# Two windowed transformer stacks: masks written by ScalarE instead of TensorE, a new order of all queues, and a one-column multiplication

## The chip, the cores and the metric

The kernel runs on the 8 cores of one Trainium2 chip. The cores don't talk to each other: four share a batch row, and each computes its own run of 214 to 382 tokens with the tokens ahead of it that it needs. The metric is the device time of the slowest core in microseconds. Runs of the kernel before gave 1022.71 (median of 3, 1022.51 to 1082.32).

## The reference

The input is x, 2 x 1024 tokens of 128 features. The reference computes

```
x = x + 0.5 * stack(layernorm(x));  x = x + attention(layernorm(x));  x = x + 0.5 * stack(layernorm(x))

stack: for each of 6 layers
  t = shift(x)                 # the upper 64 features come from the token before; the first token gets 0
  q, k, v = split(t @ Wqkv)    # 16 heads of 64
  q, k = l2norm(q) * q_scale, l2norm(k) * k_scale, then rotary with per-position scales
  sim = 8 * q k^T, masked: a query sees its own and the 32 tokens before it, none before token 0
  x = softmax(sim) v @ Wo + x
  t = shift(x);  h = layernorm(t) * g + b
  x = ((h @ W1a + b1a) * gelu(h @ W1g + b1g)) @ W2 + b2 + x
```

The middle `attention` has 16 heads of 8 and a window of 32 too; the change touches there only two semaphores.

## The kernel before, in words

Tokens are worked on in tiles of 128 (`TILES` is 6). A later layer needs fewer of them, so the first stack works on 6, 5, 5, 5, 5, 4 tiles and the second on 4, 3, 3, 3, 3, 3: 49 tiles, of which two in the first stack need keys and values only. Function `stack` runs one stack as a software pipeline over `plan.steps`. Each engine has one list of calls for step i, written out by hand at the end of its block, and takes it strictly in that order. In step i it works on tile i (projections, norms, rotary), on tile i-1 (scores, softmax, values) and on tile i-2 (output projection and feed-forward). GpSimd's list is written with its indices one further back. The order of these five lists, and the semaphore waits at the head of each helper, set all timing; no planner runs in the kernel.

One tile's way, with the names of tiles in the trace and the lines where they are made. Halves 0 and 1 are heads 0 to 7 and 8 to 15.

- TensorE `project` (L550) writes q, k or v of one half to bank 0, 1 or 2, two instructions each. ScalarE squares q and k (`square_q` L753, `square_k` L760) and copies v out (`evac_v` L768). SP then moves v into windows (`move_v`, five transfers a half).
- VectorE `rotate_q`, `rotate_k` (L859, L861) write `straight` and `crossed`; `norm_q`, `norm_k` (L883, L891) sum the squares.
- GpSimd adds both (`add_q` L1035, `add_k` L1041), takes the reciprocal root of the sums in 12 small instructions (`root`, L114 to L136, for q and k of one half together), scales (`scale_q`, `scale_k`, L1053) into `f_qk`, and makes the next tile's rotary table (`fold`, L1029).
- TensorE turns them (`turn_q` L609, `turn_k` L618) into one of three rotating banks, ScalarE copies them out (`evac_q` L775, `evac_k` L785 in two instructions).
- TensorE `scores`: an identity matmul puts the mask (bf16, 128 x 512) into the bank of scores (L562), and 32 small matmuls add q k to it (L571). VectorE takes the maximum (`top_of` L898) and writes the scores less the maximum to `probs` (`lower` L906); ScalarE `exps` (L792, with a table load).
- TensorE `turn_probs` (L627), ScalarE `evac_p` (L798, `f_pT`), TensorE `times_v` (L642) in three parts, VectorE `normalise_output` (L917, L920, `f_o_tok`), TensorE `turn_output` (L653), ScalarE `evac_o` (L805, `f_oT`), TensorE `times_wo` (L665), VectorE `attention_residual` (L931, L932).
- Feed-forward: TensorE `ffn_tokens` (L675), VectorE `moments_of` (L950, L955), GpSimd `ln_root` (L1078 `f_lvare`, L1080 `f_rstd`), VectorE `normalise_tokens` (L966), TensorE `ffn_columns` (L685), ScalarE `evac_ffn_columns` (L816), TensorE `ffn_up` (L699), ScalarE `gelu` (L826, with a table load), VectorE `gated` (L975), TensorE `ffn_down` (L711), VectorE `ffn_residual` (L986, L987).

On some cores a sequence's first token lies inside the window of tokens, at its column 172 or 386. What lies before it must not be shifted into it, so where a group of tokens is an edge tile (1 or 3), `attention_residual` and `ffn_residual` end with a multiplication of the upper 64 rows of the whole tile by `keep`, which is 1 everywhere but 0 at the first token (L938 and L991, both operands in SBUF). All cores run the same program, so all do this.

Of the kernel before, what the change touches and what calls it, by code (L numbers as in the profile page):

```python
# [22 lines left out]
P = 128  # L23
# [47 lines left out]

EDGE_TILES = sorted({(z - 1) // P for z in FIRST_TOKENS} | {z // P for z in FIRST_TOKENS} | {(z + WINDOW - 1) // P for z in FIRST_TOKENS})

# [110 lines left out]
def layernorm_to_columns(nc, base, xT, ident, psum, name, first, scratch=None, sync=None, gpsimd=None, shifted=False, keep=None, scalar=None):  # L184


    with ExitStack() as ctx:  # L187
# [16 lines left out]
        def _(dve):  # L204
# [16 lines left out]
            for t in EDGE_TILES if keep is not None else []:  # L221
                if t >= first:
                    c = column(t) + 1
                    dve.wait_ge(evacuated, (t - first) // 2 + 1)
                    dve.tensor_tensor(xT[64:P, c:c + P], xT[64:P, c:c + P], keep[64:P, c - WINDOW:c - WINDOW + P], ALU.mult)

# [53 lines left out]
class Plan:  # L280
# [24 lines left out]
    def tenants_of_step(self, i):  # L305
# [14 lines left out]
            ("V1", i - 1),  # L320
            ("V2", i - 1),
            ("OT0", i - 1),
            ("QT0", i),
            ("OT1", i - 1),
# [33 lines left out]
    def group_at_edge(self, g):  # L358
        first, size = self.groups[g]
        return any(self.tile[first + k] in EDGE_TILES for k in range(size))  # L360

# [20 lines left out]
def stack(nc, dram, const, base, xT, psum, name, plan, kept, load_constants=None, constants_loaded=None, clear=None, clear_more=None):  # L382
# [3 lines left out]
    with ctx:  # L386
# [39 lines left out]
        q_squared, k_squared, v_evac, qT_done, kT_done = (sem(x) for x in ("q_squared", "k_squared", "v_evac", "qT_done", "kT_done"))  # L426
        exp_done, pT_done, oT_done, xnT_done, gate_done = (sem(x) for x in ("exp_done", "pT_done", "oT_done", "xnT_done", "gate_done"))

# [104 lines left out]
        def _(pe):  # L533
# [19 lines left out]
            def scores(i, g):  # L553
# [3 lines left out]
                if constants_loaded and plan.of_half(i, g) == 1:  # L557
                    constants_loaded(pe)
                wait(pe, lowered, plan.of_half(i, g) - 2)
                pe.wait_ge(qT_done, plan.of_half(i, g))  # L560
                pe.wait_ge(kT_done, plan.of_key_half(i, g))
                nc.tensor.matmul(s_bank(g), ident16[:], pair_masks[:, pair_mask_at(plan.tile[i], s)], start=True, stop=False, skip_group_check=True)  # L562
                for j in range(4 * g, 4 * g + 4):
# [150 lines left out]
            for i in plan.steps:  # L714
                project(i, "q", 0)
                times_wo(i - 2)
                scores(i - 1, 0)
                turn_k(i - 1, 1)
                ffn_tokens(i - 2)
                project(i, "k", 1)  # L720
                turn_q(i - 1, 1)
                project(i, "v", 0)
                ffn_columns(i - 2)
                scores(i - 1, 1)
                ffn_up(i - 2, 0)
                ffn_up(i - 2, 1)
                ffn_up(i - 2, 2)
                project(i, "q", 1)
                project(i, "v", 1)
                turn_probs(i - 1, 0)  # L730
# [4 lines left out]
                times_v(i - 1, 2)  # L735
                project(i + 1, "k", 0)
                turn_output(i - 1, 0)
                turn_q(i, 0)
                turn_output(i - 1, 1)
                turn_k(i, 0)  # L740

        @block.scalar
        def _(act):
# [34 lines left out]
            def evac_k(i, half):  # L778
# [7 lines left out]
                last.then_inc(kT_done, 1)  # L786

            def exps(i, g):
                if not plan.whole(i):
# [39 lines left out]
            for i in plan.steps:  # L829
                evac_v(i - 1, 1)  # L830
                square_q(i, 0)
# [4 lines left out]
                evac_ffn_columns(i - 2)  # L836
                gelu(i - 2, 0)
                evac_v(i, 0)
                gelu(i - 2, 1)
# [4 lines left out]
                evac_p(i - 1, 1)  # L844
                evac_o(i - 1, 0)
                evac_q(i, 0)
                evac_o(i - 1, 1)
# [4 lines left out]
        def _(dve):  # L852
# [70 lines left out]
            def attention_residual(i):  # L923
# [9 lines left out]
                if plan.group_at_edge(g):  # L933
                    last.then_inc(edge_x1, 1)
                    dve.wait_ge(edge_x1, plan.edges_before(g) + 1)
                    if constants_loaded and plan.group_layer(g) == 0:
                        constants_loaded(dve)
                    last = dve.tensor_tensor(moved, moved, keep[64:P, c + 1 - WINDOW:c + 1 - WINDOW + wide], ALU.mult)  # L938
                last.then_inc(x1_done, 1)
# [38 lines left out]
            def ffn_residual(i):  # L978
# [9 lines left out]
                if plan.group_at_edge(g):  # L988
                    last.then_inc(edge_x2, 1)
                    dve.wait_ge(edge_x2, plan.edges_before(g) + 1)  # L990
                    last = dve.tensor_tensor(moved, moved, keep[64:P, c + 1 - WINDOW:c + 1 - WINDOW + wide], ALU.mult)  # L991
                last.then_inc(x2_done, 1)

            for i in plan.steps:
                rotate_k(i, 0)
                norm_k(i, 0)
                attention_residual(i - 2)
                top_of(i - 1, 0)
                moments_of(i - 2)
                lower(i - 1, 0)  # L1000
                normalise_tokens(i - 2)
                norm_q(i, 0)
                rotate_q(i, 0)
                rotate_k(i, 1)
                top_of(i - 1, 1)
                gated(i - 2, 0)
                gated(i - 2, 1)
                lower(i - 1, 1)
                gated(i - 2, 2)
                norm_k(i, 1)  # L1010
                ffn_residual(i - 2)
# [3 lines left out]
                normalise_output(i - 1, 2)  # L1015
                rotate_q(i, 1)

        @block.gpsimd
        def _(pool):
# [62 lines left out]
            if constants_loaded:  # L1082
                constants_loaded(pool, tables_only=True)
            for i in plan.steps:
                scale_q(i - 2, 0)
                root(i - 2, 1)
                add_q(i - 2, 1)
                scale_k(i - 2, 1)
                scale_q(i - 2, 1)
                fold(i)  # L1090
                ln_root(i - 3)
                add_k(i - 1, 0)
                root(i - 1, 0)
                add_k(i - 1, 1)
                add_q(i - 1, 0)
                scale_k(i - 1, 0)


def window_attention(nc, dram, const, base, xT, psum):
# [8 lines left out]
    with ctx:  # L1108
# [18 lines left out]
        s_full, max_done, exp_done = sem("s_full"), sem("max_done"), sem("exp_done")  # L1127
        rec_done, lowered, ones_done = sem("rec_done"), sem("lowered"), sem("ones_done")
# [4 lines left out]
        k_zeroed = sem("k_zeroed")  # L1133
        block = ctx.enter_context(nc.Block())
# [126 lines left out]
        def _(act):  # L1261
            def evac_group(g):
# [4 lines left out]
                elif g == 1:  # L1267

                    act.wait_ge(k_zeroed, 1)
                    i = nc.scalar.activation(kTall[:, WINDOW:], bank[:, 0:COUNT * P], ACT.Copy)  # L1270
                else:
                    act.wait_ge(ones_done, 1)
                    into = v_win[:, 4 * (g - 2):4 * (g - 1), :].rearrange("p j (h x) -> p j h x", x=HX)[:, :, :, 0:HD]
# [42 lines left out]
        def _(dve):  # L1316
            dve.memset(kTall[:, 0:WINDOW], 0.0).then_inc(k_zeroed, 1)

# [52 lines left out]
        def _(pool):  # L1371
            pool.memset(v_win[:], 1.0).then_inc(ones_done, 1)
            for t in range(1, COUNT):
# [187 lines left out]
```

## Time and profile before

| what | value |
|---|---|
| runs | 1022.71 us median (1022.51 to 1082.32) |
| profiled execution | 1022.02 us; its span 1020.2 us on the slowest core (1015.9 to 1020.2 over the cores) |
| granted TensorE clock, mean over the span | 0.971 to 0.977 |
| TensorE, matmuls | 937.3 us busy, 92% |
| TensorE, weight loads | 663.3 us, 65% |
| VectorE | 768.5 us, 75% |
| ScalarE | 672.1 us, 66% |
| GpSimd | 780.1 us, 76% |

A busy TensorE is not a TensorE at its peak, since matmuls are pipelined and their ends are modelled. Of the other engines the short gaps between instructions that depend on each other are not busy time. The two stacks take about 40 to 580 us and 640 to 1015 us; the middle attention lies between them.

### The profile page before, as it was taken

The numbers are of one execution on the slowest core, as the hardware profiler recorded it, in microseconds if no ns is written. First come the engines' busy times: TensorE is split into PE (matmuls) and PEld (weight loads), VectorE is DVE, ScalarE is ACT, GpSimd is POOL, SyncE is SP. The second block draws the span as 40 slices with busy tenths as digits, with TensorE's granted clock in tenths as the row PEclk, the third lists the DMA queues.
The fourth block names the chain that finished last, engine by engine and source line by source line (L and its number), as shares of the span: only waits on it lengthen the run. The fifth ranks groups of instructions, "written<-read, shape, count | busy, mean of one in ns | idle before, by whom it ended". The sixth has DMA issues, their size and how long they took to land. (4 is left out here: it accounts for less than half of the span.)

```text
span 1020.2 us, 29599 instructions; the slowest of 8 cores (1015.9 to 1020.2 us)
## 1 busy us (share of the span) xinstructions
PE 937.3 (92%) x10554; PEld 663.3 (65%) x10554; DVE 768.5 (75%) x1665; ACT 672.1 (66%) x1197; POOL 780.1 (76%) x1715
## 2 busy tenths in 40 slices
PE   3799999999999999799998688599999999999986
PEld 1367676776767766467776566267777776776764
DVE  4578878878888887678887465578887878888773
ACT  5466767767668676576766333366777867777663
POOL 4888888888888888788887040588888888888870
PEclk9899999999999999999999889799999999999997
DMA  7621252414423243131222000722333434443220
GB/s 192 186 64 46 63 131 64 98 52 131 106 56 119 65 107 110 43 106 44 66 64 65 2 1 7 236 66 60 86 110 94 129 100 132 106 116 104 61 65 9
DMA packets 59912, 88.28 MB, mean 87 GB/s; under 512 B 10876, under 2 KB 30584, under 8 KB 58232
## 3 DMA queue, kind: packets, MB, share of 16 engines
q1 hardware_dynamic: 59768, 86.39, 31.3%
q8 instruction: 87, 1.43, 0.6%
q14 instruction: 57, 0.47, 0.2%
HBM read 36.10 MB, written 0.20 MB: 36 GB/s over the span
## 5 line engine op out<-in xcount | busy, mean ns | idle before, releaser
L550 PE MATMUL psum<-f_w_qkv,xT 128*128 128x512 f32 x580 | 304.6, 624 | 7.1 <-PEq L187 3.4
L1053 POOL TENSOR_TENSOR f_qk<-f_straight,f_rnorm 128x512 f32<-128x512 f32 x192 | 197.7, 1050 | 0.2
L859 DVE TENSOR_TENSOR f_straight<-psum,f_turn_tables 128x512 f32<-128x512 f32 x192 | 131.2, 684 | 85.7 <-ACT f_squares L760 85.6
L785 ACT ACTIVATE kT<-psum 64x512 f32<-64x512 f32 x196 | 116.4, 594 | 82.2 <-PE psum L618 81.1
L805 ACT ACTIVATE f_oT<-psum 128x512 f32<-128x512 f32 x94 | 56.4, 602 | 144.8 <-PE psum L653 144.8
L861 DVE TENSOR_TENSOR f_crossed<-psum,f_turn_tables 128x512 f32<-128x512 f32 x192 | 130.5, 680 | 0.0
L1041 POOL TENSOR_TENSOR f_straight<-f_straight,f_crossed 128x512 f32<-128x512 f32 x98 | 124.7, 1272 | 5.2 <-DVE f_crossed L861 5.2
L550 PEld LDWEIGHTS psum<-f_w_qkv,xT 128*128 128x128 f32 x580 | 94.3, 196 | 51.9 <-issue 39.7
L1035 POOL TENSOR_TENSOR f_straight<-f_straight,f_crossed 128x512 f32<-128x512 f32 x94 | 119.8, 1274 | 0.0
L665 PEld LDWEIGHTS psum<-f_oT,f_w_o 128*128 128x128 f32 x752 | 90.8, 192 | 23.9 <-issue 21.8
L642 PE MATMUL psum<-v_win,f_pT 128*32 128x130 f32 x3008 | 102.7, 275 | 2.6 <-DVE xT L991 1.6
L571 PE MATMUL psum<-kT,f_qT 128*32 128x128 f32 x3008 | 102.2, 277 | 0.0
L571 PEld LDWEIGHTS psum<-kT,f_qT 128*32 128x32 f32 x3008 | 76.9, 110 | 27.7 <-issue 27.6
L665 PE MATMUL psum<-f_oT,f_w_o 128*128 128x128 f32 x752 | 91.9, 275 | 2.6 <-issue 2.6
L642 PEld LDWEIGHTS psum<-v_win,f_pT 128*32 128x32 f32 x3008 | 78.7, 108 | 21.8 <-issue 14.4
L898 DVE TENSOR_REDUCE f_neg_top<-psum 128x8 f32<-128x512 f32 x94 | 64.5, 686 | 29.8 <-PE psum L571 29.3
L920 DVE TENSOR_TENSOR f_o_tok<-psum,f_rtotal 128x384 f32<-128x384 f32 x141 | 72.4, 513 | 14.6 <-DVE f_rtotal L917 0.5
L699 PE MATMUL psum<-f_xnT,f_w 128*128 128x128 f32 (+1 forms) x564 | 77.6, 289 | 1.8 <-ACT f_xnT L816 1.8
L699 PEld LDWEIGHTS psum<-f_xnT,f_w 128*128 128x128 f32 (+1 forms) x564 | 66.8, 184 | 11.2 <-issue 11.2
L609 PEld LDWEIGHTS psum<-ident,f_qk 128*128 128x128 f32 x376 | 46.0, 143 | 39.8 <-issue 29.0
L760 ACT ACTIVATE f_squares<-psum 128x512 f32<-128x512 f32 x98 | 59.4, 606 | 17.1 <-PE psum L550 16.2
L618 PE MATMUL psum<-ident,f_qk 128*128 128x128 f32 x392 | 64.8, 289 | 5.1 <-POOL f_qk L1053 5.1
(138 smaller groups left out, 1852.3 us busy)
## 6 DMA issues: line engine op xcount, KB each, us to landing
v_win<-v_tok SPq DMA_DIRECT2D x282, 130.0 KB, 2.4
f_w_qkv<-in_Wqkv SPq DMA_DIRECT2D x12, 1024.0 KB, 7.6
v_win<-v_tok SPq DMA_DIRECT2D x188, 65.0 KB, 2.0
f_w_qkv<-in_Wqkv SPq DMA_DIRECT2D x12, 512.0 KB, 8.7
f_w_o<-in_Wo SPq DMA_DIRECT2D x12, 512.0 KB, 5.6
f_w<-in_W SPq DMA_DIRECT2D x12, 341.0 KB
f_qk_scales<-in_qk_scales SPq DMA_DIRECT2D x12, 128.0 KB, 3.1
f_w<-in_W SPq DMA_DIRECT2D x12, 128.0 KB
```

The costliest lines, as they stand in the source:

```text
L550: nc.tensor.matmul(psum[:, "qkv".index(what), :], xT[:, column(t):column(t) + P], w_qkv[:, l % 2, at:at + 512], start=True, stop=True).the ...
L571: last = nc.tensor.matmul(s_bank(g)[rows, at:at + P], qT[:, j, rows], keys, start=False, stop=True, skip_group_check=True, tile_position=( ...
L642: last = nc.tensor.matmul(bank[rows, at:at + 2 * VALUES], pT[:, j, rows], v_win[:, i % 2, b, :, j * VALUES:(j + 1) * VALUES], start=True, ...
L665: last = nc.tensor.matmul(bank[:, 0:size * P], w_o[:, l % 2, j, :], oT[:, j, 0:size * P], start=(j == 0), stop=(j == 7))
L699: last = nc.tensor.matmul(bank[0:m, part * 2 * P:part * 2 * P + wide], w_1[:, l % 2, at:at + m], xnT[:, 0:wide], start=True, stop=True, sk ...
L785: last = nc.scalar.activation(kT[r, 4 * half:4 * half + 4, h2, at:at + P], bank[r], ACT.Copy)
L859: dve.tensor_tensor(by_head(straight[:, c, :]), by_head(bank), cos.unsqueeze(1).broadcast_to([P, 8, DHEAD]), ALU.mult)
L861: return dve.tensor_tensor(halves(crossed[:, c, :]), halves(bank)[:, :, ::-1, :], sines, ALU.mult)
L920: dve.tensor_tensor(by_head(o_tok[:])[:, heads, :], bank[:, :, 0:DHEAD], spread(rtotal[:, heads], [P, 2 * (end - first), DHEAD]), ALU.mult ...
L1035: pool.tensor_tensor(straight[:, 2 * half, :], straight[:, 2 * half, :], crossed[:, 2 * half, :], ALU.add).then_inc(q_added, 1)
L1041: pool.tensor_tensor(straight[:, 2 * half + 1, :], straight[:, 2 * half + 1, :], crossed[:, 2 * half + 1, :], ALU.add).then_inc(k_added, 1)
L1053: return pool.tensor_tensor(by_head(qk[:, c, :]), by_head(straight[:, c, :]), spread(rnorm[:, at:at + 8], [P, 8, DHEAD]), ALU.mult)
```

## The change

1. **Masks.** In `scores` the identity matmul stays only for the first whole tile of a stack. For all others ScalarE's new helper `mask` copies the mask from its bf16 tile into the bank of scores, as soon as `lower` of the previous tile has read that bank, and the 32 small matmuls add to what they find (`start=False` as before). TensorE waits for the new semaphore `masked` instead of `lowered`.
2. **Order.** The lists of TensorE, ScalarE, VectorE and GpSimd are put in another order; the order of the rotating banks follows TensorE's.
3. **keep.** The multiplication covers only the column of the first token in that tile (64 x 1 instead of 64 x 128). It is done in the same tiles, 1 and 3, at the same places, with the same semaphores.
4. In the middle attention two semaphores for two clears become one that counts to 2.

```
 # plan, order of tenants of the rotating banks
             ("V2", i - 1),
+            ("QT0", i),
             ("OT0", i - 1),
-            ("QT0", i),
             ("OT1", i - 1),
 # TensorE, scores(i, g)
-                wait(pe, lowered, plan.of_half(i, g) - 2)
                 pe.wait_ge(qT_done, plan.of_half(i, g))
                 pe.wait_ge(kT_done, plan.of_key_half(i, g))
-                nc.tensor.matmul(s_bank(g), ident16[:], pair_masks[:, pair_mask_at(plan.tile[i], s)], start=True, stop=False, skip_group_check=True)
+                if plan.of_half(i, g) <= 2:
+                    nc.tensor.matmul(s_bank(g), ident16[:], pair_masks[:, pair_mask_at(plan.tile[i], s)], start=True, stop=False, skip_group_check=True)
+                else:
+                    pe.wait_ge(masked, plan.of_half(i, g) - 2)
 # TensorE, list of a step
                 project(i, "q", 1)
+                turn_probs(i - 1, 0)
                 project(i, "v", 1)
-                turn_probs(i - 1, 0)
                 ffn_down(i - 2)
 ...
                 times_v(i - 1, 2)
+                turn_q(i, 0)
                 project(i + 1, "k", 0)
                 turn_output(i - 1, 0)
-                turn_q(i, 0)
                 turn_output(i - 1, 1)
 # ScalarE, new helper
+            def mask(i, g):
+
+                if not plan.whole(i) or plan.of_half(i, g) <= 2:
+                    return
+                act.wait_ge(lowered, plan.of_half(i, g) - 2)
+                nc.scalar.activation(s_bank(g), pair_masks[:, pair_mask_at(plan.tile[i], i % 2)], ACT.Copy).then_inc(masked, 1)
 # ScalarE, list of a step
-                evac_v(i - 1, 1)
                 square_q(i, 0)
 ...
                 gelu(i - 2, 0)
+                gelu(i - 2, 1)
                 evac_v(i, 0)
-                gelu(i - 2, 1)
                 gelu(i - 2, 2)
                 exps(i - 1, 1)
                 evac_p(i - 1, 0)
                 square_q(i, 1)
                 evac_p(i - 1, 1)
+                evac_v(i, 1)
+                mask(i, 0)
+                evac_q(i, 0)
+                mask(i, 1)
                 evac_o(i - 1, 0)
-                evac_q(i, 0)
                 evac_o(i - 1, 1)
 # VectorE, both residuals (here the first)
-                    last = dve.tensor_tensor(moved, moved, keep[64:P, c + 1 - WINDOW:c + 1 - WINDOW + wide], ALU.mult)
+                    for at in plan.first_columns_of(g):
+                        last = dve.tensor_tensor(x1T[64:P, at:at + 1], x1T[64:P, at:at + 1], keep[64:P, at - WINDOW:at - WINDOW + 1], ALU.mult)
 # VectorE, list of a step
+                rotate_q(i - 1, 1)
                 rotate_k(i, 0)
-                norm_k(i, 0)
                 attention_residual(i - 2)
+                norm_q(i, 0)
                 top_of(i - 1, 0)
                 moments_of(i - 2)
+                norm_k(i, 0)
                 lower(i - 1, 0)
                 normalise_tokens(i - 2)
-                norm_q(i, 0)
+                rotate_k(i, 1)
                 rotate_q(i, 0)
-                rotate_k(i, 1)
                 top_of(i - 1, 1)
                 gated(i - 2, 0)
+                norm_k(i, 1)
                 gated(i - 2, 1)
                 lower(i - 1, 1)
                 gated(i - 2, 2)
-                norm_k(i, 1)
                 ffn_residual(i - 2)
                 norm_q(i, 1)
 ... (normalise_output, three parts)
-                rotate_q(i, 1)
 # GpSimd, list of a step
+                add_q(i - 2, 0)
+                scale_k(i - 2, 0)
                 scale_q(i - 2, 0)
                 root(i - 2, 1)
                 add_q(i - 2, 1)
+                add_k(i - 2, 1)
                 scale_k(i - 2, 1)
+                fold(i)
                 scale_q(i - 2, 1)
-                fold(i)
                 ln_root(i - 3)
                 add_k(i - 1, 0)
                 root(i - 1, 0)
-                add_k(i - 1, 1)
-                add_q(i - 1, 0)
-                scale_k(i - 1, 0)
```

## Rows read from the trace of the kernel before

**Rows 1.** The page: busy us, share of the span and count, each engine.

```profile
PE 937.3 (92%) x10554; PEld 663.3 (65%) x10554; DVE 768.5 (75%) x1665; ACT 672.1 (66%) x1197; POOL 780.1 (76%) x1715
```

**Rows 2.** Windows: length, busy us (count) of PE, PEld, DVE, ACT, POOL; clock; DMA share, GB/s.

```profile
100.00:200.00 100.00, 99.50 (x1150) 70.83 (x1149) 84.12 (x181) 73.68 (x133) 86.02 (x192) 1.00 0.35 88
```

**Rows 3.** Waits, whole span: who waited for whom, us in total, times, longest.

```profile
ACT f_oT L805 <- PE psum L653: 144.8, 47, 4.1
...
POOL f_lvare L1078 <- DVE f_moments L955: 55.3, 43, 15.2
```

**Rows 4.** Timeline of one step, GpSimd: start, us, instruction, [idle before, releaser].

```profile
305.46 0.22 POOL L1078 TENSOR_SCALAR f_lvare<-f_moments 128x1 f32<-128x1 f32 x1 [1.26 <-DVE f_moments L955]
...
307.66 0.26 POOL L114 TENSOR_SCALAR f_norm2c<-f_norm 128x16 f32<-128x16 f32 x1
...
308.29 0.21 POOL L118 TENSOR_TENSOR f_na<-f_rnorm 128x16 f32<-128x16 f32 x1
308.58 0.22 POOL L120 TENSOR_TENSOR f_nb<-f_na,f_norm2c 128x16 f32<-128x16 f32 x1
...
311.19 1.27 POOL L1041 TENSOR_TENSOR f_straight<-f_straight,f_crossed 128x512 f32<-128x512 f32 x1
312.43 1.27 POOL L1035 TENSOR_TENSOR f_straight<-f_straight,f_crossed 128x512 f32<-128x512 f32 x1
313.65 2.04 POOL L1053 TENSOR_TENSOR f_qk<-f_straight,f_rnorm 128x512 f32<-128x512 f32 x2
315.78 0.25 POOL L114 TENSOR_SCALAR f_norm2c<-f_norm 128x16 f32<-128x16 f32 x1
...
322.54 0.73 POOL L1029 TENSOR_TENSOR f_turn_tables<-tables,f_qk_scales 128x256 f32<-128x256 f32 x1
323.50 0.22 POOL L1078 TENSOR_SCALAR f_lvare<-f_moments 128x1 f32<-128x1 f32 x1 [0.23 <-DVE f_moments L955]
```

**Rows 5.** Timeline of one step, TensorE matmuls.

```profile
304.06 0.66 PE L618 MATMUL psum<-ident,f_qk 128*128 128x128 f32 x4
...
316.34 0.60 PE L653 MATMUL psum<-ident,f_o_tok 128*128 128x128 f32 x4
...
320.77 0.38 PE L562 MATMUL psum<-pair_masks,ident 128*128 128x512 bf16 x1
321.08 1.08 PE L571 MATMUL psum<-kT,f_qT 128*32 128x128 f32 x32
```

**Rows 6.** Timeline of the same step, ScalarE.

```profile
304.75 1.20 ACT L785 ACTIVATE kT<-psum 64x512 f32<-64x512 f32 x2 [1.59 <-PE psum L618]
...
313.39 0.60 ACT L798 ACTIVATE f_pT<-psum 128x512 f32<-128x512 f32 x1
```

**Rows 7.** Both `keep` lines: duration ns least/median/most; and one in the timeline.

```profile
L938 DVE TENSOR_TENSOR x1T<-x1T,keep x16: 291/1139/1146, 63.4 to 971.2; 64x128 f32<-64x128 f32 x16
...
339.63 1.15 DVE L938 TENSOR_TENSOR x1T<-x1T,keep 64x128 f32<-64x128 f32 x1
...
L991 DVE TENSOR_TENSOR xT<-xT,keep x16: 291/292/1193, 74.2 to 981.7; 64x128 f32<-64x128 f32 x16
```

**Rows 8.** Timeline of GpSimd in the step of an edge and the next.

```profile
338.58 2.04 POOL L1053 TENSOR_TENSOR f_qk<-f_straight,f_rnorm 128x512 f32<-128x512 f32 x2
340.58 0.78 POOL L1029 TENSOR_TENSOR f_turn_tables<-tables,f_qk_scales 128x256 f32<-128x256 f32 x1
342.01 0.22 POOL L1078 TENSOR_SCALAR f_lvare<-f_moments 128x1 f32<-128x1 f32 x1 [0.65 <-DVE f_moments L955]
...
360.16 0.22 POOL L1078 TENSOR_SCALAR f_lvare<-f_moments 128x1 f32<-128x1 f32 x1 [0.26 <-DVE f_moments L955]
```

**Rows 9.** Timeline of one step, VectorE.

```profile
304.19 0.69 DVE L898 TENSOR_REDUCE f_neg_top<-psum 128x8 f32<-128x512 f32 x1 [0.66 <-PE psum L571]
...
313.68 0.69 DVE L883 TENSOR_REDUCE f_norm<-f_squares 128x8 f32<-128x512 f32 x1
...
315.17 0.18 DVE L917 RECIPROCAL f_rtotal<-psum 128x6 f32<-128x6 f32 x1
```

More of the change, by code:

```diff
@@ L359, in group_at_edge, with first_columns_of @@
         first, size = self.groups[g]
-        return any(self.tile[first + k] in EDGE_TILES for k in range(size))
+        return any(first_columns(self.tile[first + k]) for k in range(size))
+    def first_columns_of(self, g):
+        first, size = self.groups[g]
+        return [c for k in range(size) for c in first_columns(self.tile[first + k])]
     def edges_before(self, g):
@@ L558, in scores @@
                     constants_loaded(pe)
-                wait(pe, lowered, plan.of_half(i, g) - 2)
                 pe.wait_ge(qT_done, plan.of_half(i, g))
                 pe.wait_ge(kT_done, plan.of_key_half(i, g))
-                nc.tensor.matmul(s_bank(g), ident16[:], pair_masks[:, pair_mask_at(plan.tile[i], s)], start=True, stop=False, skip_group_check=True)
+                if plan.of_half(i, g) <= 2:
+                    nc.tensor.matmul(s_bank(g), ident16[:], pair_masks[:, pair_mask_at(plan.tile[i], s)], start=True, stop=False, skip_group_check=True)
+                else:
+                    pe.wait_ge(masked, plan.of_half(i, g) - 2)
                 for j in range(4 * g, 4 * g + 4):
@@ L786, in evac_k, with mask @@
                 last.then_inc(kT_done, 1)
+            def mask(i, g):
+                if not plan.whole(i) or plan.of_half(i, g) <= 2:
+                    return
+                act.wait_ge(lowered, plan.of_half(i, g) - 2)
+                nc.scalar.activation(s_bank(g), pair_masks[:, pair_mask_at(plan.tile[i], i % 2)], ACT.Copy).then_inc(masked, 1)
             def exps(i, g):
@@ L844, in _ @@
                 evac_p(i - 1, 1)
+                evac_v(i, 1)
+                mask(i, 0)
+                evac_q(i, 0)
+                mask(i, 1)
                 evac_o(i - 1, 0)
-                evac_q(i, 0)
                 evac_o(i - 1, 1)
@@ L937, in attention_residual @@
                         constants_loaded(dve)
-                    last = dve.tensor_tensor(moved, moved, keep[64:P, c + 1 - WINDOW:c + 1 - WINDOW + wide], ALU.mult)
+                    for at in plan.first_columns_of(g):
+                        last = dve.tensor_tensor(x1T[64:P, at:at + 1], x1T[64:P, at:at + 1], keep[64:P, at - WINDOW:at - WINDOW + 1], ALU.mult)
                 last.then_inc(x1_done, 1)
@@ L990, in ffn_residual @@
                     dve.wait_ge(edge_x2, plan.edges_before(g) + 1)
-                    last = dve.tensor_tensor(moved, moved, keep[64:P, c + 1 - WINDOW:c + 1 - WINDOW + wide], ALU.mult)
+                    for at in plan.first_columns_of(g):
+                        last = dve.tensor_tensor(xT[64:P, at:at + 1], xT[64:P, at:at + 1], keep[64:P, at - WINDOW:at - WINDOW + 1], ALU.mult)
                 last.then_inc(x2_done, 1)
             for i in plan.steps:
+                rotate_q(i - 1, 1)
                 rotate_k(i, 0)
-                norm_k(i, 0)
                 attention_residual(i - 2)
+                norm_q(i, 0)
                 top_of(i - 1, 0)
                 moments_of(i - 2)
+                norm_k(i, 0)
                 lower(i - 1, 0)
                 normalise_tokens(i - 2)
-                norm_q(i, 0)
+                rotate_k(i, 1)
                 rotate_q(i, 0)
-                rotate_k(i, 1)
                 top_of(i - 1, 1)
                 gated(i - 2, 0)
+                norm_k(i, 1)
                 gated(i - 2, 1)
@@ L1084, in _ @@
             for i in plan.steps:
+                add_q(i - 2, 0)
+                scale_k(i - 2, 0)
                 scale_q(i - 2, 0)
@@ L1087, in _ @@
                 add_q(i - 2, 1)
+                add_k(i - 2, 1)
                 scale_k(i - 2, 1)
+                fold(i)
                 scale_q(i - 2, 1)
-                fold(i)
                 ln_root(i - 3)
```

36 lines of the change are left out of this document (16 added, 20 removed).

## The prediction

> **What bounds the kernel now.** I read the page's busy line first [rows 1]: TensorE is busy 92% of the span, GpSimd 76%, and the clock in a steady stretch is 1.00 [rows 2], so nothing is lost there. The waits come next [rows 3]: the largest, ScalarE for a turned output, is idle time of an engine with room. The one that matters is small: GpSimd waits 55.3 us in 43 pieces for the moments of the layer norm (the longest, 15.2, ends a stack, where little is left to do). So outside fills and ends GpSimd hardly waits at all, although its busy share is 76%. The timeline of one step on GpSimd [rows 4] shows why. The step goes from one `f_lvare` to the next, 305.46 to 323.50: 18.03 us. In it GpSimd idles 0.23 us for moments. The rest is instructions and the 0.08 us between two that depend on each other (the one at 308.29 ends at 308.50, the next starts at 308.58); two large ones that don't depend overlap by 0.04 (312.43 + 1.27 against 313.65). Even with the moments ready the first instruction keeps its 0.08 after the fold, so **GpSimd's floor is 18.03 - 0.23 + 0.08 = 17.89 us of a step of 18.03**.
>
> TensorE sets the 18.03 [rows 5]. From the turning of k's second half at 304.06 (`turn_k(i-1,1)`) ScalarE runs without a gap from 304.75 to the second `f_pT` ending at 313.99 [rows 6]; `times_v` needs that, ends at about 315.3, and from there TensorE issues back to back through the first mask of the next step (320.77) to the next turning of k, one step after 304.06. So the first mask of a step lies on this path, the second in the shade of ScalarE's stretch.
>
> Some steps are longer. Tiles 1 and 3 carry the multiplication by `keep`: 16 groups of 47 [rows 7] (47 is one for each whole tile). At the first place it takes 1.15 us instead of 0.29: it starts at 339.63, just after the second of two scalings on GpSimd has begun, and ends 0.16 after that has (338.58 + 2.04) [rows 8]. Everything behind it on VectorE moves, and GpSimd waits 0.65 for moments [rows 8]: that step is 18.51 (323.50 to 342.01), the next 18.15 (to 360.16). **An edge costs 0.60 us** over two ordinary steps.
>
> **The change, part by part.**
>
> Mask matmuls (all but four of 94). A mask takes TensorE 0.31 us (320.77 to 321.08) [rows 5]. The first of a step is on the path: -0.31; the second hardly, say -0.04. With o_tok ready before it is wanted (the turned output moves behind `turn_q` and `project k`), the 0.1 us of waiting before 316.34 goes too. TensorE's path would be 18.03 - 0.45 = 17.58. But `norm_q(i,0)` (0.60 from start to start) now stands ahead of `top_of(i-1,0)`, where VectorE had 0.66 to wait [rows 9], of which the missing mask takes 0.3; so the moments come some 0.25 later against TensorE: about **17.8 us**.
>
> Mask writes on ScalarE. No row shows a copy of bf16 into a bank. The nearest row is a copy of as many elements out of a bank, 0.60 [rows 6], and I take that. Bounds: 0.3, half of it, and 1.2, the pair of copies for k. Two of them and `evac_v(i,1)` go between the second `f_pT` and `evac_o`, where ScalarE idles 3.0 us a step [rows 3]. They cost nothing while that cover holds: `evac_k(i,0)` then ends 0.5 us ahead of the scores that need it. What is queued behind a mask is `evac_q(i,0)` and `evac_o`; its wait (`lowered` of the previous tile) was over in mid-step. At 1.2 each they would eat the 0.5 and hand on 0.1 or 0.2, below GpSimd's floor.
>
> The order on GpSimd: the same 35 instructions, so the sum of them stays. But `add_k(.,1)` moves from ahead of `add_q(.,0)` to directly ahead of `scale_k(.,1)`, which reads what it writes. An overlap of 0.04 becomes a gap of 0.08: **+0.12 us a step**. Bounds: 0 and 0.2. The fold moves ahead of `scale_q(.,1)` and costs nothing: the fold is a step early. **The new floor is 17.89 + 0.12 = 18.01**, above TensorE's 17.8. So an ordinary step stays at 18.0: the gain on TensorE turns into a wait of TensorE for `k_normed` at `turn_k(.,1)`. What else GpSimd could wait for: I count from `f_lvare`, 305.46, as zero. Root 0 starts at 2.2 (307.66) and `norm_k(i,0)` is done by about 0.7. After root 0 (5.73, at 311.19) come `add_q` (1.24), `scale_k` (1.02) and `scale_q` (1.02), so the scaling of q begins at 8.0 and root 1 at 9.1 instead of 10.3 (315.78), since one addition left its front. It needs `norm_q(i,1)`, which ends at 8.9 now (313.68 + 0.69) [rows 9] and by my reckoning at 8.7. Room 0.4: enough in an ordinary step.
>
> The order on VectorE and TensorE. `rotate_k(i,1)` ahead of `rotate_q(i,0)` leaves the bank of q free 0.3 us before `project q 1` wants it. `turn_q(i,0)` moves 1.3 us forward, and its `scale_q` on GpSimd is done 1.2 us sooner; `turn_probs(.,0)` before `project v 1` waits for nothing. On SP the moves of v's second half are issued at about two thirds of the step instead of at its start; five issues, no queue behind them, wanted a step later: nothing. In a fill `project k 0` of the next tile now stands behind a `turn_q` that waits for its first root: up to +0.5 us a stack.
>
> `keep` on one column. A VectorE instruction on a few elements takes 0.18 [rows 9] against 0.29. It still reads two SBUF tiles, so I let it wait for a running GpSimd instruction as now. First place (`attention_residual`): it is ready about 0.1 to 0.2 us before `scale_k(.,1)` ends, waits for that, and pushes `norm_q`, `top_of` and the moments by **0.2 us** (bounds 0 and 1.0). Second place (`ffn_residual`): its operands are there at 8.2 now (the next instruction starts at 313.68) [rows 9], behind a chain that holds the second mask's 0.31; so at about 7.9. GpSimd passes from `scale_k(.,0)` to `scale_q(.,0)` at 8.0. If `keep` is there before that it slips in and costs nothing; if not, see the rivals. GpSimd itself lost 0.05 on its fold beside `keep` (0.78 at 340.58 [rows 8], 0.73 at 322.54). The Trainium skill (SBUF — State Buffer, "Who interferes with whom") says that such a VectorE instruction and a GpSimd one that reads SBUF take a port in turn, for a whole instruction, and the loser blocks fully. By that GpSimd would have lost the whole 0.29 of each `keep`, and the edges would now give back up to 16 x 0.24 = 4 us more than the row says; I stay with the row.
>
> **The sum.** Edges: 15 (of 16, one lies in a fill) x (0.60 - 0.20) = 6.0. Ordinary steps: about 35 x 0.02 = 0.7. Ends of the stacks and the steps of keys-only tiles, where GpSimd has idle time and TensorE's chain rules: some 8 steps x 0.3 = 2.4. Fills: -1.0. Together 8.1: against the profiled execution's own 1022.0 (span 1020.2) this gives 1013.9, and the runs' median stands 0.7 above that: **1014.5 us**.
>
> **The rivals.**
> - *Second keep behind a scaling (slower).* Place: `ffn_residual` in an edge step. If it is ready later than 8.0 us after the moments' root, `scale_q(.,0)` has begun, `keep` waits 0.9, `norm_q(i,1)` ends at 9.9 and root 1 starts 0.8 us late on the engine that has no slack. For it: the longest of the 16 lasted 1.19 us, though the median is 0.29 [rows 7], and my margin is 0.1. Against: GpSimd's release comes where `keep` only just has to be there. An edge then costs 0.2 + 0.8 = 1.0 against 0.60: +6 us, less 2 for the rest: 1027. Chance 0.17.
> - *A lighter floor.* The adjacent addition costs nothing and the first `keep` is hidden: 45 x 0.12 + 3 more: 1006. Chance 0.14.
> - *TensorE was the bound and GpSimd gives way.* 45 x 0.6 for both masks and 9 for the edges: 986. The busy line says 92% for TensorE; against it stand the 17.89 of rows 4. The Trainium skill (Perfetto Trace Analysis, "Identifying the Most-Contended Engine") would have the matmuls' busy share set aside and the other engines judged by occupancy, which names GpSimd (76%) and makes this rival weaker. Chance 0.04.
> - *Nothing is given back.* The one-column `keep` waits as long as the wide one: only the ends gain: 1021. Chance 0.1.
> - *A new wait in every step.* ScalarE's masks over 1.2 us, or the margins of 0.3 to 0.5 above used up: 0.2 to 0.7 us in 45 steps: 1030 to 1050. Chance 0.08.
>
> **How the numbers follow.** The forecast has 0.47 and by its own bounds goes from 1009 to 1020. With the lighter floor below and the late `keep` above, 1004 to 1029 holds 8 in 10. Over 2% (20 us, about what a measurement of this kernel can tell from no change) faster needs less than 1002.3: the third rival and the tail of the second, 0.07. Slower than 1043: half of the last, 0.05. Within: 0.88.
>
> **What would show it.** In the changed kernel's trace: a step on GpSimd of 18.0 us, with 0.08 between `add_k(.,1)` and `scale_k(.,1)` and a wait for moments of 0.1 or less; TensorE waiting for `f_qk` of `turn_k(.,1)`, 0.2 a step; 0.6 for a mask write; edges at 18.2. Wrong if GpSimd still waits 0.2 or more in ordinary steps (then TensorE's or ScalarE's path is longer than 17.8), if the step is under 17.9 (then the floor was mis-sized), or if the second `keep` lasts about 1 us and root 1 waits for `f_norm` behind it.

## The result, and the profile after

The changed kernel takes **1033.98 us** (median of 6 runs, 1033.18 to 1034.74) against 1022.92 for the kernel before on the same chips: a ratio of **1.0115, 95% interval 1.0102 to 1.0127**. I had forecast 1014.5 in a range of 1004 to 1029. The time went the other way and lies outside the range. The profiled execution took 1033.2 us (span 1031.4) against 1022.0 (span 1020.2). In some runs the cores of one die, or of both, show a granted clock of 0.95 or less where the others show about 0.97, and their spans are longer; times and ratios below leave such runs out, and where a kernel had hardly any other, its cores at 0.97 are compared.

The page's busy line of the changed kernel, slowest core:

```profile
PE 924.6 (90%) x10462; PEld 655.2 (64%) x10464; DVE 768.7 (75%) x1665; ACT 728.2 (71%) x1287; POOL 782.1 (76%) x1715
```

Beside [rows 1] the masks did what the diff says: 90 fewer matmuls and 12.7 us less on TensorE, 90 more instructions and 56 us more on ScalarE. From the groups by line (mean ns of one, behind the busy us), and from the waits (us, times, longest):

```profile
L804 ACT ACTIVATE psum<-pair_masks 128x512 f32<-128x512 bf16 x90 | 54.8, 609 | 0.0
```
```profile
ACT kT L796 <- PE psum L629: 106.9, 51, 4.5
...
ACT f_qT L786 <- PE psum L620: 67.5, 48, 2.8
...
POOL f_lvare L1100 <- DVE f_moments L976: 42.0, 22, 16.5
...
ACT f_oT L823 <- PE psum L664: 16.7, 45, 2.7
...
PE psum L629 <- POOL f_qk L1075: 14.9, 31, 2.8
POOL f_norm2c L119 <- DVE f_norm L903: 14.4, 17, 1.2
```

A mask write lasts 0.61 us. ScalarE's idle time ahead of `f_oT` shrank from 144.8 to 16.7 [rows 3], but part of it only moved, since `evac_q` now stands ahead of `evac_o`. The other two copies waited in the kernel before:

```profile
ACT kT L785 <- PE psum L618: 81.1, 50, 3.1
...
ACT f_qT L775 <- PE psum L609: 19.5, 4, 7.3
```

Together the three waited 245.4 us (144.8 + 81.1 + 19.5) and wait 191.1 now (16.7 + 106.9 + 67.5): 54.3 less, and the mask writes take 54.8. They fit into idle time. GpSimd waits for moments half as often (22 times instead of 43), and TensorE now waits for GpSimd at `turn_k` (L629), 31 times. So far as forecast. The last line is new: GpSimd waits for the sums of squares, 17 times, 0.85 us on the mean.

An ordinary step on GpSimd, timeline of the changed kernel:

```profile
307.67 0.22 POOL L1100 TENSOR_SCALAR f_lvare<-f_moments 128x1 f32<-128x1 f32 x1
...
320.33 1.27 POOL L1057 TENSOR_TENSOR f_straight<-f_straight,f_crossed 128x512 f32<-128x512 f32 x1
321.56 1.27 POOL L1063 TENSOR_TENSOR f_straight<-f_straight,f_crossed 128x512 f32<-128x512 f32 x1
322.96 1.05 POOL L1075 TENSOR_TENSOR f_qk<-f_straight,f_rnorm 128x512 f32<-128x512 f32 x1
323.97 0.73 POOL L1051 TENSOR_TENSOR f_turn_tables<-tables,f_qk_scales 128x256 f32<-128x256 f32 x1
324.65 1.04 POOL L1075 TENSOR_TENSOR f_qk<-f_straight,f_rnorm 128x512 f32<-128x512 f32 x1
325.78 0.22 POOL L1100 TENSOR_SCALAR f_lvare<-f_moments 128x1 f32<-128x1 f32 x1
```

It lasts 18.11 us (307.67 to 325.78) against 18.03 [rows 4], with no wait printed. It isn't the same on every core: an ordinary step is 18.10 to 18.13 on cores 0, 4 and 6 of the changed kernel and 18.04 to 18.08 on the other five, where the kernel before has 18.03 to 18.05. Between `add_k` (321.56 + 1.27 = 322.83) and `scale_k` (322.96) stand 0.13 us, where two independent ones overlap by 0.04 (320.33 + 1.27 against 321.56). The next view is the step before it, which ends an edge, on GpSimd and then on VectorE:

```profile
288.82 0.23 POOL L1100 TENSOR_SCALAR f_lvare<-f_moments 128x1 f32<-128x1 f32 x1 [0.27 <-DVE f_moments L976]
...
295.81 2.04 POOL L1075 TENSOR_TENSOR f_qk<-f_straight,f_rnorm 128x512 f32<-128x512 f32 x2
298.67 0.25 POOL L119 TENSOR_SCALAR f_norm2c<-f_norm 128x16 f32<-128x16 f32 x1 [0.82 <-DVE f_norm L903]
...
307.67 0.22 POOL L1100 TENSOR_SCALAR f_lvare<-f_moments 128x1 f32<-128x1 f32 x1
```
```profile
296.43 0.36 DVE L1008 SCALAR_TENSOR_TENSOR xT<-psum,f_ffn_cols,x1T 64x128 f32<-64x128 f32 x1
296.83 1.04 DVE L1013 TENSOR_TENSOR xT<-xT,keep 64x1 f32<-64x1 f32 x1
297.90 0.69 DVE L903 TENSOR_REDUCE f_norm<-f_squares 128x8 f32<-128x512 f32 x1
```

Two scalings run from 295.81 to 297.85, so the second starts at about 296.81. The second `keep`, on 64 x 1 elements, starts at 296.83, about 0.02 later, and ends at 297.87, when that scaling does. `norm_q` follows, and root 1 starts 0.82 late. This step lasts 18.85, the one before it 18.31. Both `keep` lines of the changed kernel (duration ns least/median/most):

```profile
L959 DVE TENSOR_TENSOR x1T<-x1T,keep x16: 323/406/560, 64.3 to 981.9; 64x1 f32<-64x1 f32 x16
```
```profile
L1013 DVE TENSOR_TENSOR xT<-xT,keep x16: 1026/1036/1042, 74.8 to 992.3; 64x1 f32<-64x1 f32 x16
```

The first went from 1.14 to 0.41, the second from 0.29 to 1.04 [rows 7], in all 16 places; on the other cores the second takes 1.00 to 1.04.

The kernel before shows both outcomes of the second `keep`, on VectorE and on GpSimd. First in the step that begins at 249.69, then in the one from 286.35 to 305.46:

```profile
257.82 0.29 DVE L991 TENSOR_TENSOR xT<-xT,keep 64x128 f32<-64x128 f32 x1
```
```profile
257.88 2.13 POOL L1053 TENSOR_TENSOR f_qk<-f_straight,f_rnorm 128x512 f32<-128x512 f32 x2
```
```profile
294.56 1.18 DVE L991 TENSOR_TENSOR xT<-xT,keep 64x128 f32<-64x128 f32 x1
```
```profile
294.54 2.10 POOL L1053 TENSOR_TENSOR f_qk<-f_straight,f_rnorm 128x512 f32<-128x512 f32 x2
```

It started 0.06 us ahead of the scalings and took 0.29, or 0.02 behind their start and took 1.18. The second happened in 2 of 16 places on this core, and each of these two steps lasted 19.11 instead of 18.15 (the wait of 1.26 in [rows 4] ends one of them). In the changed kernel it happens in all 16.

**Where 11.2 us went.** Measured between the `f_lvare` of the two slowest cores (core 5 before, core 4 after): 0.8 us before the first one (65.99 and 66.82), 5.3 in the first stack (to 575.06 and 581.16), 1.6 from there to the second stack (681.70 and 689.37), 3.5 in the second (to 1007.52 and 1018.72), nothing behind it. Inside the stacks the steps with a `keep` are 6.9 us longer: an edge's two steps are mostly 37.16 against 36.66. Ten ordinary steps are 0.7 longer, and the ends of layers and stacks with the keys-only tile 1.2. Of that last term and of the 1.6, part is a matter of the core: the last step of the first stack lasts 15.85 us on four cores of the changed kernel and 17.3 to 17.4 on the other four (16.07 on all cores before), and the way between the stacks 107.1 to 108.4 (105.7 to 107.6 before). The fill of the first stack is longer on all eight: its first `f_lvare` comes at 66.8 to 69.6, where it came at 66.0 or 66.1.

### The profile page after: what moved, and what is told of

Same layout as the page of the kernel before. It is cut to its first block and busy times, and to the rows that moved or that the text cites. A ratio compares the mean times of both kernels' runs of the same rounds, so it can differ in the third digit from the quotient of the medians.

```text
span 1031.4 us, 29507 instructions; the slowest of 8 cores (1026.9 to 1031.4 us)
## 1 busy us (share of the span) xinstructions
PE 924.6 (90%) x10462; PEld 655.2 (64%) x10464; DVE 768.7 (75%) x1665; ACT 728.2 (71%) x1287; POOL 782.1 (76%) x1715
## 5 line engine op out<-in xcount | busy, mean ns | idle before, releaser
L559 PE MATMUL psum<-f_w_qkv,xT 128*128 128x512 f32 x580 | 308.3, 617 | 12.8 <-DVE f_crossed L881 8.7
L796 ACT ACTIVATE kT<-psum 64x512 f32<-64x512 f32 x196 | 116.0, 592 | 108.0 <-PE psum L629 106.9
L559 PEld LDWEIGHTS psum<-f_w_qkv,xT 128*128 128x128 f32 x580 | 91.3, 197 | 28.1 <-DVE f_crossed L881 13.9
L786 ACT ACTIVATE f_qT<-psum 128x512 f32<-128x512 f32 x94 | 55.9, 595 | 67.6 <-PE psum L620 67.5
L620 PEld LDWEIGHTS psum<-ident,f_qk 128*128 128x128 f32 x376 | 40.0, 141 | 62.6 <-issue 44.1
L903 DVE TENSOR_REDUCE f_norm<-f_squares 128x8 f32<-128x512 f32 x94 | 64.5, 686 | 15.4 <-ACT f_squares L764 11.8
L629 PE MATMUL psum<-ident,f_qk 128*128 128x128 f32 x392 | 61.6, 281 | 15.3 <-POOL f_qk L1075 14.9
L620 PE MATMUL psum<-ident,f_qk 128*128 128x128 f32 x376 | 60.7, 284 | 14.4 <-POOL f_qk L1075 6.2
```

The costliest lines, as they stand in the source:

```text
L559: nc.tensor.matmul(psum[:, "qkv".index(what), :], xT[:, column(t):column(t) + P], w_qkv[:, l % 2, at:at + 512], start=True, stop=True).the ...
L620: last = nc.tensor.transpose(bank[:, j * P:(j + 1) * P], qk[:, 2 * half, j * P:(j + 1) * P], ident[:])
L796: last = nc.scalar.activation(kT[r, 4 * half:4 * half + 4, h2, at:at + P], bank[r], ACT.Copy)
```

## The experiments

Where an expectation names a time of an edge or a gap, it is from the views above. Each ratio is against runs of the kernel before on the same chip; the changed kernel itself ran on another, so differences from its 1034.0 are between chips, whose runs of the kernel before agree within about 1 us.

**Is it the edges?** (e1) Both multiplications by `keep` left out of `attention_residual` and `ffn_residual`:

```
-                if plan.group_at_edge(g):
-                    last.then_inc(edge_x2, 1)
-                    ...
-                        last = dve.tensor_tensor(xT[64:P, at:at + 1], xT[64:P, at:at + 1], keep[...], ALU.mult)
```

> The changed kernel with both multiplications by keep left out of the two stacks (so what lies before a first token is not zeroed there; nothing else is left out). Theory A (the one-column keep costs more than the wide one did, since the second of them stands behind a scaling on GpSimd): every steady step becomes an ordinary one of 18.11 us; 14 edges give back 0.94 each and the ends of the stacks 1 to 2: 1018 to 1020 us. Rival B (ScalarE's masks or the new order lengthen every step and the edges are a side matter): at most 0.3 an edge comes back: 1028 or more.

Measured 1017.5 us (ratio 0.9955, 0.9941 to 0.9970), 16.5 less. On its slowest core the steps in mid-stack are 18.10 to 18.14, at edges and elsewhere. So the 32 one-column multiplications, with the waits around them, cost 16.5 us: theory A holds, and B falls.

**Two SBUF inputs, or any VectorE instruction?** (e2) Both places, here the second:

```
-    last = dve.tensor_tensor(xT[64:P, at:at + 1], xT[64:P, at:at + 1], keep[64:P, ...], ALU.mult)
+    last = dve.tensor_scalar(xT[64:P, at:at + 1], xT[64:P, at:at + 1], keep[64:P, ...], None, ALU.mult)
```

> The changed kernel; the one-column multiplications take keep as a per-partition scalar of a tensor_scalar, so they have one SBUF tensor to read instead of two. If they wait only because two SBUF inputs need GpSimd's running instruction to end, each lasts about 0.2 us and never 1.03: root 1 no longer waits 0.82, and of the 0.94 of an edge at most 0.2 stays: 1020 to 1023 us. If a VectorE instruction on SBUF waits for GpSimd in any form, or the narrow column itself is slow: unchanged, 1033 to 1035.

Measured 1018.9 us (0.9974, 0.9963 to 0.9984). The second `keep` of this kernel:

```profile
L1013 DVE TENSOR_SCALAR xT<-xT,keep x16: 212/214/216, 77.1 to 978.3; 64x1 f32<-64x1 f32 x16
```

It takes 0.21 us 16 times out of 16, whatever GpSimd does, in the same place of the same order. The measured 1018.9 is 15 less, and a little under the range. So in this form the same multiplication in the same place costs next to nothing. The Trainium skill (SBUF — State Buffer, "Who interferes with whom") says that a VectorE instruction with two SBUF inputs contends with one of GpSimd that reads SBUF, and that one with at most one SBUF input doesn't, outside the modes that use both ports. Counting the per-partition scalar as no such input, this trace agrees, 0.21 against 1.04; that the port is the cause is taken from there, the runs show only the two forms.

**Which of the two?** (g2) The same form for the second `keep` only:

> The changed kernel with only the second keep (ffn_residual) as a per-partition scalar; the first stays as it is. The wait of root 1 (0.82) goes and the 0.20 of the first keep stays: 16 x 0.74 = 12 less, 1021 to 1023 us. If the two keeps only cost together, or the first is the dear one: 1030 or more.

Measured 1020.5 us (ratio 0.9990, 0.9966 to 1.0014), half a us under the range. Timeline of GpSimd in this kernel: one step 18.06 (304.00 to 322.06), then one with the first `keep`, 18.25. No step is 18.85 any more, so 13.4 of the 16.5 us belong to the second `keep`.

```profile
304.00 0.22 POOL L1100 TENSOR_SCALAR f_lvare<-f_moments 128x1 f32<-128x1 f32 x1
322.06 0.22 POOL L1100 TENSOR_SCALAR f_lvare<-f_moments 128x1 f32<-128x1 f32 x1
340.31 0.22 POOL L1100 TENSOR_SCALAR f_lvare<-f_moments 128x1 f32<-128x1 f32 x1 [0.28 <-DVE f_moments L976]
```

**Place or width?** (h2) The changed kernel with `keep` over the whole tile again (`moved, moved, keep[...]` as before) at both places:

> The changed kernel with keep over the whole tile again (64 x 128, two SBUF tensors), order and masks as changed. If it is the place of the second keep behind scale_q that costs and not its width, root 1 waits 0.8 to 0.9 as with one column: 1034 to 1037 us. If one column was itself the fault (a slow form), the wide one gives the 0.74 of an edge back: 1022 to 1025.

The profiled execution took 1036.1 us. Three other runs took 1039.0 to 1040.8, in which core 6 had a span of 1037 to 1039 and the rest at most 1036.8; with them the ratio is 1.0177 (1.0154 to 1.0199). On the slowest core of the profile:

```profile
L1011 DVE TENSOR_TENSOR xT<-xT,keep x16: 1134/1146/1152, 77.5 to 993.6; 64x128 f32<-64x128 f32 x16
```
```profile
172.14 0.25 POOL L119 TENSOR_SCALAR f_norm2c<-f_norm 128x16 f32<-128x16 f32 x1 [0.96 <-DVE f_norm L903]
```

The width changes 0.11 us of it, and root 1 waits 0.96. So one column isn't the fault, though it is no cure either. The place is: in the new order the second `keep` stands behind the start of `scale_q`. Masks on TensorE don't change that: with the order alone (f2, below) it takes 0.79 or 0.80 us in all but one place.

**GpSimd's floor.** (e3) The adds swapped, all else as changed:

```
+                add_k(i - 2, 1)
                 add_q(i - 2, 1)
-                add_k(i - 2, 1)
                 scale_k(i - 2, 1)
```

> The changed kernel with add_k(.,1) ahead of add_q(.,1) on GpSimd, so that scale_k(.,1) doesn't read what the instruction just before it writes. If GpSimd's list is the bound of the ordinary step, the gap of 0.13 becomes an overlap of 0.04 and the step goes from 18.11 to 17.94: 0.17 x 45 = 7.5 us less, 1026 to 1027. If TensorE's path (my estimate was 17.8) is really at 18.1, nothing: 1033 to 1035, and GpSimd waits for moments instead.

Measured 1027.9 us (ratio 1.0063, 1.0042 to 1.0083), 6.0 less.

```profile
307.90 0.22 POOL L1100 TENSOR_SCALAR f_lvare<-f_moments 128x1 f32<-128x1 f32 x1 [0.23 <-DVE f_moments L976]
325.85 0.22 POOL L1100 TENSOR_SCALAR f_lvare<-f_moments 128x1 f32<-128x1 f32 x1 [0.15 <-DVE f_moments L976]
```

The ordinary step is 17.95 (17.93 to 17.95 over the eight cores), where it was 18.05 to 18.11. GpSimd was the bound there, and the adjacent pair of instructions costs 0.11 to 0.17, by core. The total fell 1 us less than expected. The 0.15 that is printed again as a wait for moments says that TensorE's path is close behind. With both repairs, swap and scalar `keep` (f3):

> The changed kernel with keep as a per-partition scalar and with add_k(.,1) ahead of add_q(.,1). The two faults add up if they are separate: steps of 17.95 throughout, 1019 less 0.17 x 43: 1011 to 1013 us. If TensorE's path carries 18.0 or more once GpSimd's gap is gone: 1015 or more.

Its two comparable runs took 1015.2 and 1015.7 us (ratio 0.9933, 0.9910 to 0.9956), 3 more than I had expected. Its ordinary step is 17.95 (302.92 to 320.87 in its timeline), but an edge step is still 18.2, with 0.34 of waiting for moments: the other engines' path shows there. That it is the first `keep` and `norm_q` ahead of `top_of` is read from the order of the list, and no run takes them away one by one.

**Taking the change apart.** (f1) Masks on ScalarE alone, in the old order with the wide `keep` (`mask(i, 0)` and `mask(i, 1)` behind the second `evac_p`; the merged semaphores of the middle attention come with it):

> The kernel before with the masks written by ScalarE behind the second f_pT (and the two merged semaphores of the middle attention); all lists else in the old order, wide keep. If TensorE set the 18.03 and GpSimd's floor is 17.89, an ordinary step becomes 17.9 and an edge pair gives back some 0.35 of its 36.66: 1013 to 1018 us. If ScalarE's masks hurt by themselves (queued ahead of evac_o, 0.5 to 0.6 each): 1023 or more.

Measured **1008.7 us** (1008.3 to 1009.4; ratio 0.9867, 0.9852 to 0.9883), better than I expected.

```profile
POOL f_lvare L1089 <- DVE f_moments L966: 37.2, 8, 16.6
```
```profile
282.14 0.23 POOL L1089 TENSOR_SCALAR f_lvare<-f_moments 128x1 f32<-128x1 f32 x1
300.15 0.23 POOL L1089 TENSOR_SCALAR f_lvare<-f_moments 128x1 f32<-128x1 f32 x1
318.10 0.22 POOL L1089 TENSOR_SCALAR f_lvare<-f_moments 128x1 f32<-128x1 f32 x1
```

On this slowest core (6) GpSimd waits 8 times instead of 43, in the fills, at the ends and once in mid-stack (0.39 us, a step of 18.30). The other steps in mid-stack, edges too, are 17.94 to 18.04: the slack that the masks left on TensorE's path swallowed the 0.60 of the edges, most of which I had expected to stay. That isn't so everywhere. On cores 1, 3, 5 and 7 the ordinary step is 17.90, and some edges keep their long step. On core 5 it is four of them, of 18.50 to 18.52 us, with a first `keep` of 1.16 to 1.21 us and a wait of 0.65 for moments; behind the fill, it takes 0.29 to 0.35 in the others. The edge is a matter of hundredths here too, but these cores aren't the slowest.

The order alone with the one-column `keep` (f2), the mask matmuls back on TensorE and no mask on ScalarE:

> The changed kernel with all masks back on TensorE (the matmul ahead of the scores, no mask on ScalarE): the new order and the one-column keep alone. If the new order moved the bound to GpSimd (18.11) with TensorE's path near 17.9, the mask's 0.31 puts that path at 18.2 to 18.3: 1037 to 1042 us. If ScalarE's masks are what lengthened the steps: 1023 to 1030.

Measured 1037.9 us (median of three; ratio 1.0159, 1.0135 to 1.0184). The masks on ScalarE gain 14 us in the old order and about 4 in the new one. The order, with the `keep` in it, costs 16. No run has the new order with the masks on TensorE and without a `keep`.

`keep` alone, one column as a scalar, in the kernel before (f4):

> The kernel before, masks and all lists as they were, with keep on one column and as a per-partition scalar (one SBUF tensor to read). If the edges of the kernel before cost 0.60 a pair because the first keep waits for a scaling on GpSimd, they go to 0.1 or less: 14 x 0.5 and 1 at the ends less: 1013 to 1016 us. If the edges' cost lay elsewhere: 1021 to 1023.

Measured 1011.9 us (ratio 0.9896, 0.9879 to 0.9914): the edges of the kernel before cost about 10 us. From its timeline: 18.04 (264.94 to 282.98) and 18.16 (to 301.14), where an edge's two steps were 18.51 and 18.15. The two steps of 19.11 are 18.12 and 18.16 here (the second is the one that ends at 301.14), which is 2 of the 10 us.

**The paths without GpSimd's floor.** Two of the root's twelve instructions left out, in the old order (g3) and in the new one (g4):

> The kernel in the old order with masks on ScalarE and the scalar keep, and GpSimd's root cut from 12 to 10 instructions (the product with b and the addition of 1.875 are left out, so q and k are scaled by wrong factors). This takes 4 x 0.3 = 1.2 us a step from GpSimd. If GpSimd's list is the only bound, a step follows down until TensorE's and ScalarE's path of the old order shows, which I reckon at 17.58: 990 to 994 us. If that path is already the bound: 1004 to 1007.

> The same cut of GpSimd's root (two instructions left out, q and k scaled by wrong factors) in the changed kernel with the scalar keep and the two additions swapped. It shows TensorE's path of the new order by itself. My prediction's 17.8: 1006 to 1009 us. If that path is at the 17.94 that the swap alone showed: 1012 to 1015, and the new order is 0.3 a step slower than the old one whatever GpSimd does.

Measured 994.6 us (0.9736, 0.9713 to 0.9760) and 1008.3 us (0.9868, 0.9839 to 0.9897). The first view is the old order's, the second the new one's:

```profile
277.15 0.22 POOL L1096 TENSOR_SCALAR f_lvare<-f_moments 128x1 f32<-128x1 f32 x1 [1.34 <-DVE f_moments L972]
294.98 0.22 POOL L1096 TENSOR_SCALAR f_lvare<-f_moments 128x1 f32<-128x1 f32 x1 [1.32 <-DVE f_moments L972]
312.82 0.22 POOL L1096 TENSOR_SCALAR f_lvare<-f_moments 128x1 f32<-128x1 f32 x1 [1.33 <-DVE f_moments L972]
```
```profile
280.74 0.22 POOL L1096 TENSOR_SCALAR f_lvare<-f_moments 128x1 f32<-128x1 f32 x1 [1.32 <-DVE f_moments L972]
298.71 0.22 POOL L1096 TENSOR_SCALAR f_lvare<-f_moments 128x1 f32<-128x1 f32 x1 [0.87 <-DVE f_moments L972]
316.66 0.22 POOL L1096 TENSOR_SCALAR f_lvare<-f_moments 128x1 f32<-128x1 f32 x1 [1.07 <-DVE f_moments L972]
```

Now GpSimd has 0.9 us and more to spare and the other engines' path shows: 17.83 in the old order, at edges too, and 17.95 to 18.20 in the new one. I had reckoned 17.58 and 17.8. The total of the first lies 0.6 above its range, and comes near it for another reason than the one given: the step fell less than expected, and the tile with keys only (34.9 to 32.9 us between its two `f_lvare`) and the fills fell with the shorter root. The total of the second lies in the range for a path of 17.8, but the path is the 17.95 of the other branch; that the number fits is luck.

**The best combination** in the old order, masks on ScalarE and scalar `keep` (g1, and the same kernel again, h1):

> The kernel before in its old order with both other parts: masks written by ScalarE behind the second f_pT, keep as a per-partition scalar on one column. With the masks alone GpSimd never waited and its step was 17.95 to 18.04. If the 0.05 to 0.15 over its floor of 17.89 come from the wide keep standing in its way, they go at the edges: 1005 to 1007 us. If GpSimd's floor is all there is: 1008 to 1009.

> The same kernel as g1_old_order_all: old order, masks on ScalarE, scalar keep. Six of its cores had spans of 1001 to 1003 us. If those are its time, 1003 to 1006 us, 3 to 5 under the masks alone, since the wide keep no longer stands in GpSimd's way; if the scalar keep adds nothing once GpSimd is the bound, 1008 to 1009.

The totals don't settle it. Of 16 runs only one had no core at 0.95 or less: 1010.9 us, its longest span 1009.1 on core 4. The others took 1019 to 1044, one 1129, and most runs of the kernel before on these two chips took 1039 to 1043. The ratios, 0.9969 (0.9651 to 1.0287) and 1.0009 (0.9981 to 1.0038), say nothing of the kernel. Six cores of the first profile had spans of 1000.9 to 1002.9; the eight of the masks alone had 1003.3 to 1006.9. Steps are 17.92 throughout (280.98, 298.90, 316.83 in core 0's timeline), edges too. With the wide `keep` a core whose ordinary step was 17.95 had 18.01 in each step with one. So the scalar `keep` still gives about 0.06 in each of the 32 places once GpSimd is the bound, an estimate of 2 us; a clean total isn't shown. The measured best stays the masks alone, 1008.7, which beats both kernels.

## Why the prediction was wrong, point by point

- **The bound: right.** GpSimd's floor governs the step. With the masks off TensorE its steps are 17.94 to 18.04 (f1, slowest core), and without the wide `keep` 17.92 (g1), against a floor of 17.89; shortening its list shortened the step until the other path showed at 17.83 (g3).
- **The second `keep`: the step that failed.** The prediction put it at 7.9 us after `f_lvare`, ahead of the change of hands at 8.0, and so at no cost, with a margin of 0.1. It came at 8.01 (296.83 less 288.82), behind the start of `scale_q`, every time. It then takes 1.04 us and starts root 1 0.82 late, on the engine without slack. The mechanism stood in the first rival, with a late root of 0.8 and a chance of 0.17. The trace before spoke for more: its `keep` slipped in with 0.06 to spare and in two places missed by 0.02. The prediction named the longest, 1.19, but didn't look at its step of 19.11. A margin below the spread of such a chain is nearer to an even chance than to one in six. The `keep` instructions together cost 16.5 us (e1), the second one 13.4 (g2); the order of the queues, not the one column, brings it there (h2).
- **The sum, term by term** (profiled executions: 1013.9 forecast, 1033.2 measured, 19.3 apart). Edges: 6.0 less forecast, 6.9 more measured. Ordinary steps: 0.7 less, 0.7 more. Ends of the stacks and keys-only tiles: 2.4 less, 1.2 more. Fills: 1.0 more, 2.4 more, the way between the stacks included. So two thirds of the miss is the edges. The ends gained nothing that shows, and why the fills grew is open.
- **The rival's own price was low:** 1027 for 1034. It took the floor as 18.01, and kept the gain at the ends.
- **Ordinary steps: the term for the adjacent addition was mis-sized.** 0.12 a step; the gap is 0.13 where I had 0.08, so 0.17 with the lost overlap, and the swap gave back 0.11 to 0.17 (e3). Forecast as 18.01, the step is 18.04 to 18.08 on five cores and about 18.11 on three; what sets those three apart isn't known.
- **TensorE's path: mis-sized in both orders.** 17.58 forecast for the old order without masks and 17.83 shown (g3); 17.8 for the new one and 17.95 shown, 18.20 at an edge (g4). It was hidden by the floor, so it cost nothing in the changed kernel, but it caps the repaired one (f3).
- **Mask writes: right.** 0.61 us each for 0.60, and covered. Where TensorE had been the bound, they are worth 14 us (f1).
- **The first `keep`: right.** 0.20 forecast, 18.31 against 18.11 measured.
- **What `keep` takes from GpSimd: about right.** I had stayed with the 0.05 of one row. With the masks alone (wide `keep`) core 6 has ordinary steps of 17.95; over 16 steps with 13 such multiplications (84.12 to 372.14) it took 288.0 us, which is 0.8 more, 0.06 for each. The two scalings beside a `keep` above last 2.13 where they last 2.04 elsewhere. By the rule of the Trainium skill (SBUF — State Buffer, "Who interferes with whom"), whose loser blocks for the whole instruction, it would have been 0.29 to 0.50 each, their length there; this trace doesn't agree, and the measurement decides.

## What to carry to other kernels

Work out each engine's floor for one step from its timeline, the gaps between dependent instructions included: an engine with 76% busy share can be the bound, and what is saved elsewhere then mostly fills with waiting. Where an instruction now and then takes four times its median, find the step it stands in and its distance from what it collided with, before moving its neighbours. When queues are reordered, look for VectorE instructions with two SBUF operands and for what GpSimd runs at that moment; a place that was free can be taken afterwards, for every repetition. Giving the small operand as a per-partition scalar removed this wait in all 32 places (e2), and is worth doing before any order is tuned.

## What the hardware showed that I had not expected

A VectorE multiplication of 64 x 1 elements took 1.04 us where a GpSimd instruction had begun about 0.02 us before it, and 0.21 us in the same place with one SBUF tensor to read. The wait is nearly the same for 64 x 128 elements (1.15), and where those started 0.06 us ahead of the GpSimd instruction they took 0.29 and cost GpSimd less than 0.1. And on GpSimd the distance between a large addition and the instruction that reads its result is 0.13 us, where between small ones it is 0.08 [rows 4].
